# A graph network layer on one core: packing pieces paced, eleven early rounds, a last round in another order

### Which function is being tuned?

```python
all_msgs = jnp.einsum('nh,thd->ntd', h, message_W) + message_b
msg = all_msgs[src, edge_type]
messages = jax.ops.segment_sum(msg, dst, num_segments=num_nodes)
gi = messages @ gru_w_ih.T + gru_b_ih
gh = h @ gru_w_hh.T + gru_b_hh
r = jax.nn.sigmoid(i_r + h_r)
z = jax.nn.sigmoid(i_z + h_z)
n = jnp.tanh(i_n + r * h_n)
out = (1.0 - z) * n + z * h
x = _layernorm(x + out, axis=-1)
```

### What was edited?

Four edits, all in the schedule but for the root.

1. `pack` lets every piece wait for the piece before it, in all steps, and no longer for columns of the step before.
2. `EARLY` is 11. There are 187 early tiles and 188,564 edges are packed, in 117 rows; 1398 packed tiles are used, one tile more in all. The number of rounds and the six tiles of the last stay. The field steps stand two behind each group of rounds 8 and 9, the zeroing and numbering in round 10.
3. In the last round TensorE makes the sums of the six tiles behind the x half of the gates, the second half of the spread loops has a bank of its own (`agg[2]`), and the loop weights stand behind the last products, with a semaphore for them. VectorE's `finish_out` is split into `finish_sum` (to the statistics) and `finish_norm` (root and output), and other work stands between the two. ScalarE's order follows.
4. The root computes with half of (variance + eps), made in one operation; a Newton step has two operations and not three, its sign flips with each step, and the constant of the start makes it come out right.

```diff
-    EARLY = 10
+    EARLY = 11
-        FIELD_STEPS = {(EARLY - 2, 0): (0, 1, 2), (EARLY - 2, 1): (3, 4, 5), (EARLY - 2, 2): (6, 7, 8),
-                       (EARLY - 1, 0): (9, 10, 11)}
+        FIELD_STEPS = {(EARLY - 3 + n // 6, n // 2 % 3): (n, n + 1) for n in range(0, 12, 2)}
-                if isinstance(r, int) and r == EARLY - 2:
+                if isinstance(r, int) and r == EARLY - 3:
                     fields_as_floats(r)
...
             def last_round():
                 r = LAST
+                finish_rz(r - LAG - 1)
                 copy_x_T(r - LAG)
-                finish_rz(r - LAG - 1)
+                finish_n(r - LAG - 1)
                 copy_counts(r)
-                finish_n(r - LAG - 1)
                 copy_loops(r)
+                copy_sums(r, 0)
+                finish_rz(r - LAG)
                 copy_x_T(r - 1)
-                finish_rz(r - LAG)
                 finish_n(r - LAG)
-                copy_sums(r, 0)
                 finish_rz(r - 1)
                 finish_n(r - 1)
...
-                    wait_used(dve, packing, base + i if one_by_one and i else base - 6 + min(i + 2, 6) if base else 0)
+                    wait_used(dve, packing, base + i)
...
-                    return nc.vector.tensor_scalar(var_eps[s][:, :], mean_var[s][:, 1:2], EPS, None, ALU.add)
+                    return nc.vector.tensor_scalar(var_half[s][:, :], mean_var[s][:, 1:2], EPS, 0.5, ALU.add, ALU.mult)
...
-                if step == 1:
-                    return nc.vector.tensor_scalar(root_b[s][:, :], root_a[s][:, :], -0.5, 1.5, ALU.mult, ALU.add)
-                return nc.vector.tensor_tensor(rstd[s][:, :], rstd[s][:, :], root_b[s][:, :], ALU.mult)
+                return nc.vector.scalar_tensor_tensor(out=rstd[s][:, :], in0=root_a[s][:, :], scalar=1.5,
+                                                      in1=rstd[s][:, :], op0=ALU.subtract, op1=ALU.mult)
...
             def last_round():
                 r = LAST
                 finish_pre(r - LAG - 1)
+                finish_sum(r - LAG - 1)
+                add_messages(r - 1, msg)
                 add_loops(r)
-                add_messages(r - 1, msg)
                 make_messages(r - LAG, r)
                 loop_x(r - 1, 0)
-                loop_x(r - 1, 1)
-                finish_out(r - LAG - 1)
+                loop_x(r - 1, 1, agg[2])
+                finish_norm(r - LAG - 1)
                 finish_pre(r - LAG)
-                finish_out(r - LAG)
+                finish_sum(r - LAG)
                 add_messages(r, agg[1])
+                dve.wait_ge(last_loops_applied, 1)
                 make_messages(r - 1, r + 1)
+                finish_norm(r - LAG)
                 finish_pre(r - 1)
                 finish_out(r - 1)
...
                 count_tiles(r, offs)
+                gates_from_x(r - LAG)
+                sum_tiles(r, 0, offs)
                 spread_loops(r, 0)
-                spread_loops(r, 1)
-                make_gates(r - LAG)
-                wait_loops(r)
-                for t in range(TYPES):
-                    nc.tensor.matmul(msg[:, APPLIED:TURNED], w_type[:, t, :], sums[:, t, APPLIED:TURNED],
-                                     start=t == 0, stop=t == TYPES - 1)
-                sum_tiles(r, 0, offs)
-                gates_from_x(r - 1)
+                spread_loops(r, 1, agg[2])
+                gates_from_messages(r - LAG)
...
                 last.then_inc(applied, 1)
+                wait_loops(r)
+                pe.wait_ge(added, r)
+                for t in range(TYPES):
+                    last = nc.tensor.matmul(msg[:, APPLIED:TURNED], w_type[:, t, :], sums[:, t, APPLIED:TURNED],
+                                            start=t == 0, stop=t == TYPES - 1)
+                last.then_inc(last_loops_applied, 1)
+                gates_from_x(r - 1)
                 gates_from_messages(r - 1)
```

More of the change, by code:

```diff
@@ L830, in step, with pack @@
                 dve.wait_ge(prep, steps[0])
[L832 removed]
+            def pack(name, make, width=6 * PIECE, size=PIECE):
                 base = AT[name] - 6
@@ L1018, in add_loops, with loop_x @@
                 ins.then_inc(loops_added, 1)
-            def loop_x(j, h):
+            def loop_x(j, h, bank=turn):
                 dve.wait_ge(x_turned_ready, j + 1)
@@ L1399, in turn_x, with spread_loops @@
                 nc.tensor.transpose(xt, x_next[:, :], ident[:, :]).then_inc(xt_ready, 1)
-            def spread_loops(r, h):
+            def spread_loops(r, h, bank=turn):
                 pe.wait_ge(loops_ready, r - (EARLY - 1))
-                if h == 1:
+                if bank is not turn:
+                    pe.wait_ge(sums_copied[2], r)
+                elif h == 1:
                     pe.wait_ge(loop_x_ready[0], r - (EARLY - 1))
@@ L1410, in spread_loops @@
                 for t in range(4):
-                    last = nc.tensor.matmul(turn[:, t * P:(t + 1) * P], spread[:, 4 * h + t, :], loops[:, :], start=True, stop=True)
+                    last = nc.tensor.matmul(bank[:, t * P:(t + 1) * P], spread[:, 4 * h + t, :], loops[:, :], start=True, stop=True)
                 last.then_inc(spread_done[h], 1)
```

29 lines of the change are left out of this document (16 added, 13 removed).

### What does the profiler show before the change?

The page is one execution under the profiler, slowest core; times in us unless marked ns, Lnnn a source line. Parts: engine busy times, 40 slices in busy tenths (PEclk is TensorE's granted clock), DMA queues, the critical chain, the costliest instruction groups (busy, mean ns, idle before and its releaser), DMA issues. The chain is left out here.

```text
span 2045.2 us, 36875 instructions
## 1 busy us (share of the span) xinstructions
PE 1444.7 (71%) x8011; PEld 1120.8 (55%) x8109; DVE 1141.5 (56%) x4039; ACT 606.8 (30%) x1579; POOL 1518.9 (74%) x1596
## 2 busy tenths in 40 slices
PE   2667577767777777777777677776777777777775
PEld 2555465555555555555555455555555555655554
DVE  6676355555555555555555555455555555555555
ACT  3222522323232222323232232323232322323321
POOL 7777767777777777777777777777777777777773
PEclk9767788888888888887888988888778888888878
DMA  5222222222222222222222222222222222222221
GB/s 116 54 57 62 54 57 60 64 60 63 64 60 64 60 64 60 64 60 64 60 64 64 60 64 60 64 60 64 60 63 64 60 64 60 64 60 64 64 60 32
DMA packets 96735, 127.24 MB, mean 62 GB/s; under 512 B 31075, under 2 KB 70895, under 8 KB 96710
## 3 DMA queue, kind: packets, MB, share of 16 engines
q0 software_dynamic: 50688, 103.91, 20.2%
q1 hardware_dynamic: 45842, 23.04, 4.1%
q10 hardware_dynamic: 180, 0.00, 0.0%
HBM read 120.42 MB, written 6.40 MB: 62 GB/s over the span
## 5 line engine op out<-in xcount | busy, mean ns | idle before, releaser
L575 POOL DMA_INDIRECT rows<-in_x_dram,idx x1414 | 1338.1, 946 | 442.6 <-issue 403.5
L1369 PE MATMUL agg<-onehot,rows 128*128 128x128 f32 x3134 | 598.9, 344 | 102.1 <-DMA rows<-in_x_dram,idx 65.0
L1390 PE MATMUL msg<-sums_room,w_type 128*128 128x320 f32 (+1 forms) x1568 | 497.5, 478 | 199.4 <-issue 197.7
L1369 PEld LDWEIGHTS agg<-onehot,rows 128*128 128x128 f32 x3134 | 495.2, 237 | 170.0 <-issue 158.4
L1390 PEld LDWEIGHTS msg<-sums_room,w_type 128*128 128x128 f32 x1568 | 329.4, 217 | 392.2 <-issue 308.6
L636 ACT ACTIVATE sums_room<-agg 128x512 f32<-128x512 f32 x295 | 176.1, 597 | 540.0 <-PE agg L1369 539.7
L986 DVE TENSOR_TENSOR onehot<-code_T,codes 128x640 f32<-128x640 f32 (+1 forms) x295 | 244.3, 865 | 57.1 <-PE agg L1369 56.5
L1411 PE MATMUL turn<-loops,spread 16*128 16x128 bf16 x712 | 84.5, 250 | 221.6 <-ACT loops L636 219.4
L1025 DVE TENSOR_TENSOR sums_room<-turn,x_turned 128x512 f32<-128x512 f32 x178 | 123.1, 692 | 200.8 <-PE turn L1411 200.2
L636 ACT ACTIVATE counts<-cnt 128x192 f32<-128x192 f32 x99 | 32.7, 330 | 638.7 <-PE cnt L1352 631.4
L575 POOL DMA_INDIRECT rows<-in_x_dram,src_T x153 | 163.0, 1066 | 48.2 <-issue 46.3
(11 more groups left out here) (167 smaller groups left out, 1214.4 us busy)
## 6 DMA issues: line engine op xcount, KB each, us to landing
rows<-in_x_dram,idx POOLq DMA_INDIRECT x1414, 2.5
x_next<-in_x_dram SPq DMA_DIRECT2D x97, 64.0 KB
x_tile<-in_x_dram SPq DMA_DIRECT2D x97, 64.0 KB
out_dram<-out_tile SPq DMA_DIRECT2D x97, 64.0 KB
rows<-in_x_dram,src_T POOLq DMA_INDIRECT x153, 2.5
work<-in_dst_dram SPq DMA_DIRECT2D x1, 607.5 KB
work<-in_src_dram SPq DMA_DIRECT2D x1, 607.5 KB
work<-in_edge_type_dram SPq DMA_DIRECT2D x1, 607.5 KB
```

Source lines behind the costliest of these rows:

```text
L575: nc.gpsimd.indirect_dma_start(out=to, out_offset=None, in_=x[:, :], in_offset=bass.IndirectOffsetOnAxis(ap=index, axis=0),).then_inc(done ...
L1369: last = nc.tensor.matmul(agg[c][:, ds(offs[c][k] * TYPES, CODES)], (rows_second if second else rows)[:, start + k, :], onehot[c][:, k, :] ...
L1390: nc.tensor.matmul(msg[:, 0:cols], w_type[:, t, :], sums[:, t, 0:cols], start=t == 0, stop=False, skip_group_check=True)
```

### How long did it take before?

| | us |
|---|---|
| median of three runs | 2046.14 (2045.62 to 2048.99) |
| the profiled execution | 2046.9 |
| its span | 2045.2 |
| GpSimd busy | 1518.9 (74%) |
| TensorE busy | 1444.7 (71%) |
| VectorE busy | 1141.5 (56%) |
| ScalarE busy | 606.8 (30%) |
| mean busy share of the DMA engines | 20.2% gathers, 4.1% other |

### Faster or slower?

Change in run time: -1.2%.

The changed kernel takes **2021.80 us** (median of four runs, 2020.96 to 2023.72), the kernel before 2045.88 beside it (2041.25 to 2048.99). The ratio is 0.9883, 95% interval 0.9865 to 0.9902. The forecast was 2025.7 in a range of 2019.5 to 2034: right in sign and range, 3.9 us too slow. The profiled execution took 2022.53, its span 2020.8.

A forecast was written before the change was run, and what follows sets the result against it. GpSimd's queue of 1584 row gathers, one per 1.25 us, with its losses and the tail, was taken as the bound. Terms summing to -20.45 us took the profiled 2046.9 to 2026.45; median 0.8 lower: 2025.7, range 2019.5 to 2034.

The forecast's parts named there:

- The gathers that were held: GpSimd gathers of 9.61 and 5.42 us beside unpaced packing pieces; pacing lets them in: -7.0 and -3.7 us.
- the two stretches: Packing from 14.71 us on, then `shift` and `next`: -7.0 and -3.7 us by pacing.
- The first stretch: Packing from 14.71 to 25.8 us: ten gathers lose 1.7 us instead of 8.7, -7.0.
- `shift` and `next`: Second packing stretch: 4 or 5 gathers lose 0.8 us instead of 4.5, -3.7.
- The new wait: GpSimd before gather 51, at round 3, waits for the sums of round 2: +1.6 us (0 to 4).
- Moves and fields of rounds 3 to 7: Paced series there last longer, so gathers lose 5.7 us instead of 4.1: +1.6.
- The passage: From early to packed tiles: eleven early rounds cut GpSimd's index waits from 11.6 to 2.6 us, -9.0 (-6 to -11.5).
- The last round: Tail behind the last gather: reordered work and a shorter root end it earlier, -5.4 us (-3 to -7).
- 1: Rival at the packing: a paced series holds a gather as an unpaced one does; 2040 us, chance 0.11.
- 2: Rival at the packing: all paced series but the conditional copies hold a gather; 2056 us, chance 0.04.
- 3: Rival: the early to packed passage keeps its waits, +9.0 us, 2035 us; chance 0.07.
- 4: Rival: the last round brings nothing, +5.4 us, 2031 us; chance 0.08.

The follow-up runs named there:

- pace_only: The kernel before with every packing piece waiting for the one before it, nothing else: 2038.43 us, ratio 0.9951.
- changed_again: The changed kernel timed once more, unaltered, beside the kernel before on another chip: 2022.68 us, ratio 0.9883.
- norm_first: The changed kernel with root and output of tile 96 ahead of the messages of tile 97 again: 2024.61 us, one run.
- root_only: The kernel before with the shorter root alone: 2046.21 us, ratio 0.9985.
- own_x_tile: The changed kernel with tile 96 of `x` in a buffer of its own, filled at the start: 2020.36 us, one run.
- late_sums: The changed kernel with the sums of the last tiles behind the second half of the gates again, on TensorE and ScalarE: 2023.31 us, one run.
- rounds_only: The kernel before with eleven early rounds and the new field steps, pieces unpaced: 2032.49 us, ratio 0.9921.
- last_and_root: The kernel before with the changed kernel's last round and root, ten early rounds and unpaced pieces: 2039.40 us, ratio 0.9951.

### Why the prediction held, and where its terms were off

- **The gathers that were held: right.** Forecast -10.7 for the two stretches and +1.6 for the wait that this brings, in all -9.1; gathers 0 to 51 lose 4.6 instead of 14.3: -9.7. The first stretch lost 1.6 us (1.7 reckoned), `shift` and `next` 1.1 (0.8). That pacing lets gathers in was argued from the conditional copies alone, and pace_only bore it out. (The 9.61 us span 24 packing pieces, from 17.28 to 25.77, and not some thirty.)
- **The new wait: right in size by luck, wrong in place and cause.** The prediction had one wait of 1.6 us before gather 51 and none before gather 34, with a margin of 0.9. There were two, of 0.81 and 0.85 above the usual. Before gather 51 it said that the weights of round 1, 5.5 us long, make the sums of round 2 late. But the 5.5 come from a row at the low clock; at the high one they took 2.84, and VectorE came last: masks behind two longer series. And TensorE's clock fell to 0.67 in the sums themselves; in changed_again it stayed at 1.00, and there was no such wait. Before gather 34 VectorE's flag came 4.7 us later and not 4.1 (38.21 for 33.48), and the sums of round 0 5.0 (45.64 for 40.63). Of the 4.7, 0.5 is no work of the change: the packing itself began at 15.22 and not at 14.71, when its targets had landed; from there to the flag it is 4.2 more. Over the eight profiles with paced pieces this wait is none in the three with the flag at 37.38 to 37.52, and 0.61 to 1.11 us above the usual in the five with it at 37.98 to 38.61; the one before gather 51 is 0 to 1.27. So they come and go from run to run.
- **Moves and fields of rounds 3 to 7: mis-sized.** +1.6 forecast; gathers 68 to 136 lost 3.4 us instead of 3.1: +0.3. The conditional copies were paced before, and the extra microseconds of the series met fewer gathers than I gave them.
- **The passage: mis-sized.** -9.0 forecast, -10.4 measured (13.0 to 2.6). The sums of round 10 began at 241.05 and not at 245.1: those of round 8 stood 2.0 us earlier than reckoned, and from round 9 to round 10 it was 22.8 us and not 24.5. The zeroing began 5.0 us behind them and not 3.0, at 246.04 and not 248.1. In the end the indices of gather 203 were there at 269.8 and not 272.9, GpSimd at 269.5 and not 270.3, and the wait of 2.6 us became 0.35. On the other side the two gathers beside the numbering lost 2.2 us instead of 1.3.
- **The last round: right in size by luck, through two errors that cancel.** -7.2 in its own work instead of -5.4, and +2.0 at TensorE's low granted clock ahead of it, of which the prediction had nothing. So the last sums began 4.8 us behind the last gather's start, where the prediction had said within 3.5. Of the mechanisms it named, the messages ahead of the root (norm_first), the root (root_only, 1.5 us for 1.8) and the load of `x_tile` as what then comes last (own_x_tile) are borne out; that the sums come first brings nothing (late_sums). `out_tile` of 95 came 3.8 us earlier, counted from the end of the weights, where I had 2.7; which part of the order gave the rest was not taken apart.
- **Everything else** lost 0.7 us less between gathers 240 and the last, and the first gather started 0.1 earlier. Both lie within what profiles of one kernel differ by.

The sum of -20.45 thus missed by 3.9: 0.6 at the start, 1.3 in the moves, 1.4 at the passage, and the 0.8 of the last point, less rounding. The rivals: 1 and 2 fell by pace_only, 3 by rounds_only, 4 by last_and_root.

### What carries over to other kernels?

Where another engine must get in between the instructions of a long series, a short wait between them can be worth more than their overlap: here 0.12 us a piece bought 8 us. A series lengthened on one engine is paid for by the next thing that stands behind it on that engine, so look there first, and move what others wait for ahead of the series; here that gave the sums behind it 2.4 us. Before a small wait is put down to an edit, look for it in a second profile: of the two here, one was gone in another profile of the same kernel. A duration taken from a row holds only for the clock of that row. When a tail is reordered, measure each move by itself: of the moves here one of the most visible, the early sums, gave nothing, while the work put into a wait of 2 us gave just that.

### What did the runs show of the hardware?

A GpSimd gather that begins beside overlapping VectorE pieces with two SBUF operands can be held for up to 9.61 us, over 24 pieces, and gets in where such a series ends (2.88 us with one stop between two series, 1.27 at most beside packing pieces with a stop at each). Every gather of over 1.3 us up to 300 us ended 0.82 or 0.83 us behind the end of a VectorE instruction, 39 in fourteen profiles. One of them, of 1.43 us, stood behind a `tensor_scalar` of 0.74 us with one tensor input, so two such inputs are not needed for a short hold. Whether the first of them is held at all differed between kernels with the same unpaced pieces: 9.61, 9.26, twice 8.91, and once 1.21 us. And the granted clock of TensorE late in the last rounds was 0.50 in one profile and 1.00 in the next, and the end of the weights stood 2 us apart between them, as much as one of the edits brings. The same sixteen matmuls of the weights took 5.19 us at 0.51 and 2.84 us at 1.00.
